# Cross attention's output projection split over two blocks, its second half in one block with the delta rule

### What is the reference?

```python
# L1 cross attention: 16 heads of 32, q, k, v and the probabilities fake-quantised
v = _fq_sym(v, axis=2)                      # one scale for each head and channel
attn = softmax(einsum('bhqd,bhkd->bhqk', q, k))
attn = _fq_unsigned(attn, axis=-1)
out = einsum('bhqk,bhkd->bhqd', attn, v)
x = x + out.reshape(B, N, C) @ Wp + bp
# L1 delta rule
h = _layernorm(x)
q, k, v = silu(dwconv(h @ Wq)), silu(dwconv(h @ Wk)), silu(dwconv(h @ Wv))
...
```

### Which lines change?

`o` and `oT` are allocated outside of the attention. The value scale is applied where a pair's output is written. In the last 15 steps of the attention the first half of `o` is transposed, copied and multiplied by its half of the output weights into bank 2, and the bias is added to x. The second half is no block of its own any more: it is returned as a part that stands ahead of the delta rule in one block, and the end of the stage between the two is gone. The delta rule's bodies are unchanged but for their indentation (they are plain functions now, handed to `in_one_block`), which leaves its loads first in SyncE's program of that block.

```diff
-def cross_attention(env, loads, delta_weights):
+def cross_attention(env, loads, delta_weights, o, oT):
...
+        TURN_AT, HALF_AT = STEPS - AHEAD + 3, STEPS - AHEAD + 10
...
                         if k >= LP:
                             weighted(k - LP)
+                        if k == TURN_AT:
+                            pe.wait_ge(s_out, STEPS - EARLY_CH)
+                            pe.wait_ge(o_done, NP // 2)
+                            nc.tensor.transpose(env.bank[0][:, 0:P], o[:, 0:4, :].rearrange("p a d -> p (a d)"), env.ident[:]).then_inc(o_turned, 1)
+                        if k == HALF_AT:
+                            pe.wait_ge(oT_copied, 1)
+                            pe.wait_ge(wp_loaded, 32)
+                            for u in range(2):
+                                nc.tensor.matmul(env.bank[2][0:C, :], oT[:, 0, u * C:(u + 1) * C], wp[:, u, :], start=u == 0, stop=False)
...
-                            last = nc.vector.tensor_scalar(o[lanes, p, :], o_ps(p)[lanes, u * HD:(u + 1) * HD], s_[lanes, NX + 1:NX + 2], None, ALU.mult)
+                            last = nc.vector.scalar_tensor_tensor(o[lanes, p, :], o_ps(p)[lanes, u * HD:(u + 1) * HD], s_[lanes, NX + 1:NX + 2], sv[lanes, head],
+                                                                  ALU.mult, ALU.mult)
...
+                        if k == TURN_AT + 1:
+                            dve.wait_ge(o_turned, 1)
+                            nc.vector.tensor_copy(oT[:, 0, :], env.bank[0][:, 0:P]).then_inc(oT_copied, 1)
+                        if k == HALF_AT + 1:
+                            dve.wait_ge(wp_loaded, 32)
+                            nc.vector.tensor_tensor(env.x[:], env.x[:], bp, ALU.add).then_inc(x_biased, 1)
...
-            with nc.Block() as block:
-                    for u in range(2):
-                        lanes = slice(u * C, (u + 1) * C)
-                        last = nc.vector.tensor_tensor(o[lanes], o[lanes], by_head[lanes, u], ALU.mult)
...
+        def vector(dve):
+            dve.wait_ge(oT_full, 1)
+            nc.vector.tensor_copy(oT[:, 1, :], env.bank[1][:, 0:P]).then_inc(oT_ready, 1)
+            dve.wait_ge(y_full, 1)
+            dve.wait_ge(x_biased, 1)
+            Steps(dve, step)(nc.vector.tensor_tensor(env.x[:], env.x[:], env.bank[2][0:C, :], ALU.add))
+
+        def tensor(pe):
+            pe.wait_ge(o_done, NP)
+            nc.tensor.transpose(env.bank[1][:, 0:P], o[:, 4:8, :].rearrange("p a d -> p (a d)"), env.ident[:]).then_inc(oT_full, 1)
+            pe.wait_ge(oT_ready, 1)
+            for u in range(2):
+                last = nc.tensor.matmul(env.bank[2][0:C, :], oT[:, 1, u * C:(u + 1) * C], wp[:, 2 + u, :], start=False, stop=u == 1)
+            last.then_inc(y_full, 1)
+
+        return Part(lambda sp: None, tensor, lambda act: None, lambda pool: None, vector)
...
-        cross_attention(env, loads, delta_weights)
-        env.end_stage()
+        o, oT = env.sb(ctx, "o", [P, NP, HD]), env.sb(ctx, "oT", [P, 2, P])
+        projected = cross_attention(env, loads, delta_weights, o, oT)
...
-        delta_rule(env, delta_weights, early, last_weights)
+        in_one_block(env.nc, projected, delta_rule(env, delta_weights, early, last_weights))
         env.end_stage()
```

More of the change, by code:

```diff
@@ L1657, in cross_attention @@
         sq = env.sq
-        o = sb("o", [P, NP, HD])
         sv, rsv = sb("v_scale", [P, D]), sb("v_scale_inv", [P, D])
@@ L1665, in cross_attention @@
         wp_loaded = sem("wp_loaded")
+        o_turned, oT_copied, x_biased = sem("o_turned"), sem("oT_copied"), sem("x_biased")
+        TURN_AT, HALF_AT = STEPS - AHEAD + 3, STEPS - AHEAD + 10
         with ExitStack() as actx:
@@ L1874, in pair_out @@
                             lanes = slice(u * C, (u + 1) * C)
-                            last = nc.vector.tensor_scalar(o[lanes, p, :], o_ps(p)[lanes, u * HD:(u + 1) * HD], s_[lanes, NX + 1:NX + 2], None, ALU.mult)
+                            head = slice((2 * p + u) * HD, (2 * p + u + 1) * HD)
+                            last = nc.vector.scalar_tensor_tensor(o[lanes, p, :], o_ps(p)[lanes, u * HD:(u + 1) * HD], s_[lanes, NX + 1:NX + 2], sv[lanes, head],
+                                                                  ALU.mult, ALU.mult)
                         last.then_inc(o_done, 1)
@@ L1914, in _ @@
                             pair_out(p - 1)
-        with ExitStack() as octx:
-            oT = sb("oT", [P, 2, P], c=octx)
-            o_ready, oT_full, oT_ready, y_full, step = (sem(n) for n in ("o_ready", "oT_full", "oT_ready", "y_full", "y_step"))
-            with nc.Block() as block:
[L1921 to L1924, removed]
-                    for u in range(2):
-                        lanes = slice(u * C, (u + 1) * C)
-                        last = nc.vector.tensor_tensor(o[lanes], o[lanes], by_head[lanes, u], ALU.mult)
[L1928 to L1950, removed]
@@ new lines, in _ @@
+                        if k == TURN_AT + 1:
[4 more added lines that the diff above has]
+                            nc.vector.tensor_tensor(env.x[:], env.x[:], bp, ALU.add).then_inc(x_biased, 1)
+        oT_full, oT_ready, y_full, step = (sem(n) for n in ("oT_full", "oT_ready", "y_full", "y_step"))
@@ new lines, in sync @@
+        def sync(sp):
+            for u in range(weights.FIRST, RING):
+                weights.load(sp, u)
+            for u in range(RING, len(UNITS)):
+                sp.wait_ge(lin_full, u - RING + 1)
+                weights.load(sp, u)
+            sp.wait_ge(lin_full, RING)
+            sp.dma_start(wo[:], ins["L1_attn_Wo"].rearrange("(h p) n -> p h n", p=P)).then_inc(wo_loaded, 16)
+            sp.wait_ge(lin_full, len(UNITS))
+            next_weights.begin(sp, range(3))
+            sp.wait_ge(linT_full, len(UNITS))
+            sp.wait_ge(zb_ready, N_BLOCKS)
+            next_weights.begin(sp, (3, 4))
@@ new lines, in tensor, with beta_logits, transposes, beta_over_lanes @@
+        def tensor(pe):
+            norm.tensor(pe, misc)
+            pe.wait_ge(norm.nxT_ready, 1)
+            def beta_logits():
+                pe.wait_ge(small_loaded, 16)
+                for c in range(ND):
+                    last = nc.tensor.matmul(misc[0:C, 0:HH], norm.nxT[:, c, :], wb[:, c, :], start=c == 0, stop=c == ND - 1)
+                last.then_inc(beta_full, 1)
+            def transposes(u):
+                pe.wait_ge(lin_ready, u + 1)
+                if u >= 2:
+                    pe.wait_ge(linT_used, u - 1)
+                for j in range(HU):
+                    last = nc.tensor.transpose(linT_ps[u % 2][:, j * P:(j + 1) * P], lin[u % 2][:, j * P:(j + 1) * P], env.ident[:])
+                last.then_inc(linT_full, 1)
+            def beta_over_lanes():
+                pe.wait_ge(diag_ready, 1)
+                pe.wait_ge(built, 5)
+                for i in range(2):
+                    last = nc.tensor.matmul(wide[:, i * BANK:(i + 1) * BANK], ones[0:C], bdiag.rearrange("p h t -> p (h t)")[:, i * BANK:(i + 1) * BANK],
+                                            start=True, stop=True)
+                last.then_inc(betaB_full, 1)
+            def step_products():
+                pe.wait_ge(ks_ready, 2)
+                pe.wait_ge(act_ready, len(CONV))
+                pe.wait_ge(betaB_ready, 1)
+                for h in range(HH):
+                    for i in range(2):
+                        last = nc.tensor.matmul(by_step[i * C:(i + 1) * C, h, :], kq[:, i, h, :], kq[:, 0, h, :], start=True, stop=True)
+                last.then_inc(gh_full, 1)
+            def block_product(q_):
+                (s, n), g = BLOCKS[q_ // NG], q_ % NG
+                if q_ == 0:
+                    pe.wait_ge(kc_ready, 1)
+                if q_ >= 2:
+                    pe.wait_ge(zb_in, q_ - 1)
+                heads = slice(g * HG, (g + 1) * HG)
+                nc.tensor.matmul(zb_ps[q_ % 2][:, 0:2 * P].rearrange("p (i h t) -> p i h t", i=2, h=HG), kc[:, s, heads, :].rearrange("p h l -> p (h l)"), kq[:, :, heads, of(n)],
+                                 start=True, stop=True).then_inc(zb_full, 1)
+            for u in range(len(UNITS)):
+                pe.wait_ge(w_loaded[u % RING], 16 * (u // RING + 1))
+                if u >= 2:
+                    pe.wait_ge(lin_ready, u - 1)
+                for c in range(ND):
+                    for half in range(2):
+                        last = nc.tensor.matmul(lin_ps[u % 2][half * C:(half + 1) * C, :], norm.nxT[:, c, :], w[u % RING][:, c, half * BANK:(half + 1) * BANK],
+                                                start=c == 0, stop=c == ND - 1)
+                last.then_inc(lin_full, 1)
+                if u:
+                    transposes(u - 1)
+                if u == 1:
+                    beta_logits()
+                if u == 4:
+                    beta_over_lanes()
+                if u == len(UNITS) - 2:
+                    step_products()
+            transposes(len(UNITS) - 1)
```

(216 more changed lines are left out.)

500 lines of the change are left out of this document (105 added, 395 removed).

### What does the profiler show before the change?

One profiled execution on the slowest core, in us unless ns is written; L12 is line 12 of the kernel. 1 busy time (PEld: TensorE's weight loads), 2 busy tenths in 40 slices (PEclk: granted clock), 3 DMA queues, 4 the chain that ended last, 5 costly groups with the idle time before them and its releaser, 6 DMA issues. The chain is left out here.

```text
span 1315.2 us, 17518 instructions; the slowest of 8 cores (1289.0 to 1315.2 us)
## 1 busy us (share of the span) xinstructions
PE 1187.0 (90%) x6343; PEld 762.0 (58%) x6343; DVE 953.4 (72%) x1737; ACT 527.9 (40%) x833; POOL 421.3 (32%) x359
## 2 busy tenths in 40 slices
PE   6999999999989998997999999969999967978657
PEld 4675665765756876656755566724555542456522
DVE  4686686785876986559876567878999953688831
ACT  3252243432422342323333234317999964610011
POOL 2242333332432342213323233115666631332100
PEclk8999999999988887999899999979999998977769
DMA  9979959967745436223499964548888788893000
GB/s 264 274 225 266 263 182 279 286 177 220 211 151 164 121 106 208 68 72 96 115 310 307 292 200 140 152 143 291 282 291 278 227 277 274 283 296 106 1 5 5
DMA packets 154470, 259.99 MB, mean 198 GB/s; under 512 B 17736, under 2 KB 78280, under 8 KB 154256
## 3 DMA queue, kind: packets, MB, share of 16 engines
q1 hardware_dynamic: 133936, 207.04, 52.2%
q10 hardware_dynamic: 20448, 51.83, 12.7%
HBM read 206.24 MB, written 52.59 MB: 197 GB/s over the span
## 5 line engine op out<-in xcount | busy, mean ns | idle before, releaser
L461 POOL TENSOR_TENSOR kv_ctxT_lo<-kv_ctxT,kv_ctxT_hi 128x512 fp32r<-128x512 f32 (+1 forms) x101 | 130.2, 1289 | 510.4 <-ACT kv_ctxT_hi L425 510.4
L444 ACT ACTIVATE kv_keys<-banks,kv_k_bias 128x512 f32<-128x512 f32 (+1 forms) x104 | 69.8, 671 | 400.5 <-PE banks L404 389.5
L394 PE MATMUL banks<-kv_w_hi,kv_ctxT_hi 128*128 128x512 f32 x404 | 175.2, 434 | 12.0 <-POOL kv_ctxT_lo L461 7.3
L394 PE MATMUL banks<-kv_w_lo,kv_ctxT_hi 128*128 128x512 f32 x404 | 165.0, 408 | 0.0
L394 PE MATMUL banks<-kv_w_hi,kv_ctxT_lo 128*128 128x512 f32 x404 | 164.0, 406 | 0.0
L404 PE MATMUL banks<-kv_ctxT_hi,kv_w_lo 128*128 128x512 f32 (+1 forms) x416 | 163.3, 393 | 0.0
L404 PE MATMUL banks<-kv_ctxT_hi,kv_w_hi 128*128 128x512 f32 (+1 forms) x416 | 163.2, 392 | 0.0
L404 PE MATMUL banks<-kv_ctxT_lo,kv_w_hi 128*128 128x512 f32 (+1 forms) x416 | 163.2, 393 | 0.0
L475 POOL TENSOR_TENSOR kv_keys<-kv_keys,kv_over_scale 128x512 f32<-128x512 f32 (+1 forms) x104 | 134.1, 1291 | 90.3 <-ACT kv_keys L453 90.3
L1572 PE MATMUL banks<-common 64*128 64x512 f32 (+1 forms) x416 | 121.3, 651 | 11.5 <-DVE common L1601 8.0
L394 PEld LDWEIGHTS banks<-kv_w_hi,kv_ctxT_hi 128*128 128x128 f32 x404 | 79.8, 197 | 68.7 <-issue 42.4
(11 more groups left out here) (402 smaller groups left out, 2039.9 us busy)
## 6 DMA issues: line engine op xcount, KB each, us to landing
kv_ctxT<-ctxT SPq DMA_DIRECT2D x50, 512.0 KB, 8.4
v_d<-kv_values SPq DMA_DIRECT2D x25, 1024.0 KB, 6.0
k_d<-kv_keys SPq DMA_DIRECT2D x200, 128.0 KB, 5.7
common<-ctxT SPq DMA_DIRECT2D x24, 1024.0 KB, 12.4
common<-ctx ACTq DMA_DIRECT2D x48, 512.0 KB
common<-k_d SPq DMA_DIRECT2D x44, 512.0 KB, 5.2
ca_values<-v_d ACTq DMA_DIRECT2D x24, 544.0 KB, 5.4
common<-L_ffn_Wg SPq DMA_DIRECT2D x8, 1024.0 KB, 11.1
```

The costliest lines, as they stand in the source:

```text
L394: last = self.env.nc.tensor.matmul(bank[0:self.rows(j), :], a[:, c, cols], b[:, c, D:2 * D], start=c == 0 and m == 0, stop=c == ND - 1 and ...
L444: nc.scalar.activation(self.kb[i % self.KB][:, 0:self.padded(g)], self.kbank[i % 2][:, 0:self.padded(g)], ACT.Identity, bias=self.bk[:, b: ...
L461: self.env.nc.gpsimd.tensor_tensor(self.c_lo[g % 2][:, :, cols], self.raw[n % self.RAW][:, :, self.in_load(t)], self.c_hi[g % 2][:, :, col ...
```

### What were the times without the change?

| what | value |
|---|---|
| median of 3 runs | 1327.09 us (1315.99 to 1334.2) |
| profiled execution, time | 1316.94 us |
| its span, slowest core (3) | 1315.2 us |
| spans of the cores | 1289.0 to 1315.2 us |
| granted TensorE clock, mean of each core | 0.923 to 0.948 |
| busy share on core 3 | PE 90%, DVE 72%, ACT 40%, POOL 32% |

### Faster or slower?

New time over old: 0.9863, so faster.

| | before | changed |
|---|---|---|
| median | 1321.54 us (4 runs, 1315.16 to 1334.2) | 1299.62 us (4 runs, 1292.57 to 1313.47) |
| profiled execution | 1316.94 us, span 1315.2 (core 3) | 1293.91 us, span 1291.9 (core 7) |
| ratio | | 0.9863 [0.9818, 0.9907] |

The account below looks back on a forecast made before the run. The prediction took the seam to be bound by its chain of dependent operations, with no other engine or transfer limiting it. 4.9 us taken out less 1 us of handshakes gave net 4 us; predicted 1321 us, range 1310 to 1331.

Parts of the forecast that it names:

- The seam: Last product with the values to the delta rule's first projection matmul: about 14 us, with 4.9 us taken out.
- The barrier and the scaling: In the seam: barrier before the statistics 1.42 us, value scale 0.85, table load's start some 0.2, all removed.
- One transpose less and a shorter copy: From the scaling's end to the first matmul: 1.20 us becomes about 0.8, a saving of 0.4.
- The four matmul records left behind: In the seam: half of eight records taking 5.38 us remain, slow kind at 3.4 us, saving 2.0.
- The work moved among the last steps: Transpose, four matmul records, copy and bias addition go mostly into idle time at 1060 to 1079 us; new handshakes cost 1 us.
- the feared 10 us of waiting: Near 1070 us: an output weight landing late, at 1079.8, holds TensorE for 10 us, giving 1332 us; chance of slower 0.02.
- Nothing was counted behind the seam: Query weights asked for some 9 us earlier, but steps behind them are held by VectorE and ScalarE, so no gain.
- The step that failed is the last one: Whole program: net 4 us, 0.3%, less than the runs' spread of 1316 to 1334, so 1321 us.
- The forecast that the time stays within 2%: Whole program: chance 0.95 of staying within 2%, against 0.03 faster by over 2% and 0.02 slower.

Follow-up runs that it names:

- each half of the change alone: Against the kernel before: whole projection heading one block with the delta rule, ratio 0.9977; half the projection early, block and stage end put back, 0.9959.
- the three that differ from them in a part: Kernel before with only o and oT moved, 0.9941; changed kernel with whole projection at the block's head, 0.9977; changed kernel with block and stage end back, 0.9959.

### Why was the prediction wrong, and what the first 1.4% was made of?

The main cause of the measured outcome: of the 22 us between the medians (1321.54 to 1299.62), about 6 are the change's and about 16 are the clock that happened to be granted to TensorE in code that the change doesn't touch. Over all executions, cores with a mean clock of at least 0.938 took 1293.2 us before (278 cores) and 1286.9 us with the change (194 cores), 6.3 less or 0.5%; cores at 0.918 to 0.929 took 1308.7 (136) and 1302.6 us (60), 6.1 less. What follows the attention's first step took 440.1 us on the mean of 16 profiled cores before and 433.5 on that of 32 with the change, 6.6 less. A pair of cores whose clock is granted at 0.81 for some 155 us from about 380 us on ends 16 us later, in either kernel. The slowest core is the time: in the first comparison 2 of 4 executions of the changed kernel had all eight cores free of it, and none of before ended under 1315 us. The 16 us are what is left of the 22. The traces show such a pair in the one execution of before that was profiled; of the three others no core's clock is on record. Three more comparisons of the same two kernels gave ratios of 0.990, 0.991 and 0.996; the first one's interval, 0.9818 to 0.9907, leaves out the 0.995 that cores of like clock show.

Point by point:

- The seam, from the last product with the values to the first projection matmul of the delta rule, was said to lose 4.9 us. It lost 5.9, from 14.4 to 8.5 on the mean core. The chain of one operation after another was read rightly, and what leaves it comes off the end.
- The barrier and the scaling (1.42 and 0.85 us, with 0.2 for ScalarE's table load) were to bring 2.5 us. They brought 1.4, 0.9 and 0.2. With the two stages in one block and the whole projection at its head the seam was only 2.0 us shorter, as the eight matmul records took half a microsecond longer there. One transpose less and a shorter copy were to bring 0.4 us, and did (1.10 to 0.69).
- The four matmul records left behind were taken at the slow kind, 3.4 us, a saving of 2.0. On core 7 they took 3.12 us, on core 2 of the same execution 1.93, with the clock at 1.00. Windows of core 7 and then of core 2 of the changed kernel:

```profile
1062.40:1066.40 4.00, 3.42 (x5) 0.70 (x5) 0.34 (x2) 1.28 (x1) 3.55 (x14) 0.68 1.03 352
1066.40:1070.40 4.00, 0.74 (x6) 0.55 (x6) 2.34 (x6) 0.57 (x2) 0.00 (x0) 0.50 1.01 315
```

```profile
1057.00:1060.00 3.00, 1.93 (x4) 0.47 (x4) 0.94 (x3) 0.74 (x1) 2.91 (x11) 1.00 1.02 320
```

  In the 32 cores of four profiled executions the seam was 7.8 to 8.0 us on 17 and 8.7 to 9.5 on the others. That is the term of the seam that was too small: the way from the first of these records to the addition to x was 3.0 us shorter on the mean core (5.44 to 2.44), since on half of the cores the four ran at the full clock. Why is open. TensorE stands idle ahead of the transpose for 1.27 us now and for 2.17 before, but with both stages in one block and the whole projection at its head it was 1.27 us too, and the eight records took 4.95 to 6.33 us on each of eight cores, where at 1.93 for four they would take 3.9: the shorter gap alone doesn't keep the clock up. With half of the projection moved and the barrier put back the seam was 10.55 us, 3.8 less than before, and two of eight cores had the 1.93 us.
- The work moved among the last steps was put at 1 us of new waiting. Those steps took 25.1 us instead of 24.4, so 0.7. The output weights were there in time, and the feared 10 us of waiting, said to give 1332 us (on 1321 it would be 1331), didn't come.
- Nothing was counted behind the seam. The projections of the delta rule were 0.9 us and the last experts 0.6 us shorter on the mean core. More than half of the 0.9 isn't the change's: cores 4 and 5 of before had their clock at 0.81 just there (56.1 and 56.4 us), and the 14 others took 52.0 against the changed 51.6. The 0.6 come mostly from five of the 16 cores of before, which took 48.3 to 48.7 us where all others took 46.7 to 47.6; no run isolates a cause.
- The step that failed is the last one: from a net of 4 us the forecast went to 1321 us with a range of 1310 to 1331, taking the spread of the runs of before (1316 to 1334) as noise that the new runs would share. It counted nothing for the clock that is granted to each core, and the spread follows it: a later execution of before that took 1329.8 us had its slowest pair of cores at 0.894 and 0.893. The profile of before had four cores that took 1289.0 to 1298.7 us at a clock of 0.940 to 0.948, and two at 0.923 and 0.926 that took 1311 and 1315; the program could end at about 1299 us without any change, as soon as no pair of cores was slowed. Later executions did: six of the kernel before in which all eight cores had a mean clock of at least 0.938 took 1299.9 to 1305.7 us. With 6 us less this is the 1292.6 to 1293.9 us of the fastest two runs, and the range should have gone down to about 1290. The forecast that the time stays within 2% held, that it wouldn't move measurably did not.

Left open: whether the change makes the lowered stretch rarer. The share of cores at the higher clock was above that of before in all three comparisons that have both on record (50 to 46%, 79 to 62%, 75 to 60%), a difference that shuffling the executions within each comparison reaches between one and two times in a hundred; but each half of the change alone showed none (44 and 40% beside the 46% of before), and the stretch begins in code that is the same in both. No mechanism was shown.

### What carries over to other kernels?

On a program of several cores read each core's span beside its granted clock before any difference in the times is put down to a change; compare cores of like clock, and measure a change in a seam by the seam. A chain in which every operation waits for the one before is the place where small things count: here a barrier, a scaling, a transpose and half of eight matmul records were 5.9 us of 14.4. And when two partial kernels are to show what each part of a change is worth, see first whether a third part is in both: here the removed scaling was, and the two gains of 2.0 and 3.8 us can't be added.

### What did the runs show of the hardware?

- TensorE's granted clock had a third level besides 0.50 and 1.00: 0.81, on 26 of the 64 cores of eight profiled executions and always on both cores of a pair (0 and 1, 2 and 3, and so on). On 20 of them it began near 380 us and lasted for about 115 us and then, behind some 7 us at 0.50, about 40 us, in the kernel before, in the changed one and in the three that differ from them in a part. On six it began elsewhere, as near 500 us (cores 2 and 3 of the kernel before with only two tiles moved) and near 1080 us (cores 4 and 5 of before). A 512-column matmul record took 433 ns there, 393 ns at the full clock, and a core with the stretch near 380 us lost about 16 us.
- After the last product with the values TensorE has some 1.3 us without work in the changed kernel. On 17 of 32 cores the four records behind it still ran at the full clock (1.93 us on core 2), on the others in part at half of it (2.55 to 3.29 us, 3.12 on core 7). With eight records behind the same 1.3 us none of eight cores stayed at the full clock (4.95 to 6.33 us).
